# Graph network: the preparation reordered, and the first four groups of rows gathered in it

### Which function is being tuned?

```python
# x [50000, 128], src and dst [25000] (edges sorted by dst), edge_attr [25000, 96]
def scatter_mean(x_t, src, dst, n):
    agg = segment_sum(x_t[src], dst, num_segments=n)
    deg = segment_sum(ones_like(dst), dst, num_segments=n)
    return agg / clip(deg, 1.0)[:, None]

def L0(x0, src, dst):
    x = relu(layer_norm(scatter_mean(x0 @ W1 + b1, src, dst, n), g1, be1))
    x = relu(layer_norm(x + scatter_mean(x @ W2 + b2, src, dst, n), g2, be2))
    return x @ Wo + bo + x0

def L1(x, dst, edge_attr, u):
    e = segment_sum(edge_attr, dst, n) / maximum(cnt, 1.0)
    h = concatenate([x, e, u[0]], 1) @ V1 + c1
    h = relu(batch_norm(h) * gamma + beta)      # moments over the 50000 nodes
    return h @ V2 + c2

x = layernorm(x + L0(x, src, dst))
out = layernorm(x + L1(x, dst, edge_attr, u))
```

### What does the change do?

Sources and destinations are loaded into SBUF from the inputs and no longer from the padded scratch copies; the ends of the last row are set by VectorE beforehand. The scratch copies are still made, for the rows of tiles used by the search. VectorE casts the sources first, TensorE turns them, and `src_idx` is ready ahead of all else. GpSimd gathers groups 0 to 3 by it into `xg_a`, which now lives outside stage A, and between group 0 and group 1 does small steps that it did before. VectorE's other work is reordered: degrees, then biases, then the search tables last. `neg_first` is made by VectorE from two columns instead of by a select on GpSimd, and the unused `src_col` is gone. In stage A the pipeline of gathers starts with group 4.

```diff
+        xg_a = [fills.enter_context(nc.sbuf_tensor(f"xg_a{b}", [P, TG, D], f32)) for b in range(NB)]
+        gat_a = sems("a_rows_gathered")
...
                 def _(sp):
+                    sp.wait_ge(tails_ok, 2)
+                    sp.dma_start(dst_t[0:FULL, :], rows(dst[0:FULL * 2 * P])).then_inc(dst_in, 16)
+                    sp.dma_start(dst_t[FULL:TQ, 0:TAIL], line(dst[FULL * 2 * P:E])).then_inc(dst_in, 16)
+                    sp.wait_ge(tails_ok, 3)
+                    sp.dma_start(nxt_t[0:FULL, :], rows(dst[1:FULL * 2 * P + 1])).then_inc(dst_in, 16)
+                    sp.dma_start(nxt_t[FULL:TQ, 0:TAIL - 1], line(dst[FULL * 2 * P + 1:E])).then_inc(dst_in, 16)
                     sp.dma_start(be1_bc[:, :], bcast(be1)).then_inc(be1_in, 16)
...
                 def _(pool):
...
+                    pool.wait_ge(idx_ok, 1)
+                    for b in range(NB):
+                        for j in range(TG):
+                            at = b * TG + j
+                            pool.indirect_dma_start(xg_a[b][:, j, :], None, x[:, :],
+                                                    bass.IndirectOffsetOnAxis(ap=src_idx[:, at:at + 1], axis=0)
+                                                    ).then_inc(gat_a[b], 16)
+                        if b == 0:
+                            pool.memset(part_is[:, :], 1.0).then_inc(g_step, 1)
...
+                            pool.memset(ones[:, :], 1.0)
+                            pool.memset(fill_ye[:, :, D:YW], 0.0)
 
                 @block.scalar
                 def _(act):
+                    act.wait_ge(tails_ok, 1)
+                    act.dma_start(src_t[0:FULL, :], rows(src[0:FULL * 2 * P])).then_inc(src_in, 16)
+                    act.dma_start(src_t[FULL:TQ, 0:TAIL], line(src[FULL * 2 * P:E])).then_inc(src_in, 16)
+                    act.wait_ge(tails_ok, 4)
+                    act.dma_start(prv_t[1:FULL, :], rows(dst[2 * P - 1:FULL * 2 * P - 1])).then_inc(dst_in, 16)
+                    act.dma_start(prv_t[0:1, 1:2 * P], line(dst[0:2 * P - 1])).then_inc(dst_in, 16)
+                    act.dma_start(prv_t[FULL:TQ, 0:TAIL + 1], line(dst[FULL * 2 * P - 1:E])).then_inc(dst_in, 16)
                     act.dma_start(src_s[0:E], src).then_inc(copied, 16)
                     act.dma_start(dst_s[1:E + 1], dst).then_inc(copied, 16)
...
                     act.wait_ge(copied, 16 * 5)
-                    act.dma_start(src_t[:, :], rows(src_s)).then_inc(idx_loaded, 16)
-                    act.dma_start(dst_t[:, :], rows(dst_s[1:EP + 1])).then_inc(idx_loaded, 16)
-                    act.dma_start(nxt_t[:, :], rows(dst_s[2:EP + 2])).then_inc(idx_loaded, 16)
-                    act.dma_start(prv_t[:, :], rows(dst_s[0:EP])).then_inc(idx_loaded, 16)
...
                 def _(dve):
...
+                    dve.wait_ge(src_in, 32)
+                    dve.tensor_copy(src_f[:, :], src_t[:, :]).then_inc(src_f_ok, 1)
+                    dve.wait_ge(pe_step, SRC_TURNED)
+                    for j in range(2):
+                        last = dve.tensor_copy(src_idx[:, j:TILES:2], ps_i[j][:, 0:TQ])
+                    last.then_inc(idx_ok, 1)
...
-        def gather(pool, table, idx, idx_copied, rows, gat, summed, n, b, f):
+        def gather(pool, table, idx, idx_copied, rows, gat, summed, n, b, f, ahead=0):
 
             wait(pool, summed, n - NB + 1)
-            pool.wait_ge(idx_copied, n + 1)
+            pool.wait_ge(idx_copied, n + 1 - ahead)
...
                     def get(n, b, f):
-                        gather(pool, x[:, :], idx, idx_copied, xg, gat, summed, n, b, f)
-
-                    def body(t):
-                        staged(GROUPS, get, t, 3)
-                    for n in range(3):
-                        get(*unit(n))
-                    pipeline(pool, GROUPS, body)
+                        gather(pool, x[:, :], idx, idx_copied, xg, gat, summed, n, b, f, NB)
+                    pipeline(pool, GROUPS, lambda t: staged(GROUPS, get, t, NB))
...
-                    for n in range(NB + 1):
-                        indices(*unit(n))
+                    indices(*unit(NB))
```

More of the change, by code:

```diff
@@ L221, in build_gnn @@
             ps_y = ps("ps_y")
+            ps_c = ps("ps_c")
             away_i = tb("away_i", [P, 1], i32)
[L223 to L228, removed]
+            row_sign = tb("row_sign", [SROWS, 1])
+            row_half = tb("row_half", [SROWS, 1])
             be1_in = sem("be1_loaded")
             loaded = sem("weights_loaded")
-            zeroed = sem("ident_zeroed")
-            ident_ok = sem("ident_ready")
-            pads_ok = sem("pads_ready")
+            (IDENT_ZEROED, IDENT, PADS, ONES, AWAY, TILES_SET, PARTS_SET, PARTS_CUT, PARTS, HEADS_SET, COUNTS,
+             SIGNS) = range(1, 13)
+            g_step = sem("prologue_gpsimd_steps")
+            tails_ok = sem("tails_of_edges_set")
             copied = sem("edges_copied")
-            idx_loaded = sem("indices_loaded")
-            idx_f = sem("indices_float")
-            C_TURNED, C_Y, IDX_TURNED, RUNS_TURNED, CARRY_TURNED, DEG_TURNED = range(1, 7)
+            src_in = sem("sources_loaded")
+            dst_in = sem("destinations_loaded")
+            tiles_in = sem("tiles_of_destinations_loaded")
+            src_f_ok = sem("sources_float")
+            idx_ok = sem("source_indices_ready")
+            put_f_ok = sem("put_indices_float")
+            SRC_TURNED, PUT_TURNED, RUNS_TURNED, C_TURNED, CARRY_TURNED, DEG_TURNED, C_Y = range(1, 8)
             pe_step = sem("prologue_tensor_steps")
@@ L255, in build_gnn @@
             col = lambda a: a.rearrange("(p o) -> p o", o=1)
+            rows = lambda a: a.rearrange("(q n) -> q n", n=2 * P)
             bcast = lambda a: line(a).to_broadcast([P, D])
@@ L270, in build_gnn @@
             ]
+            FULL = E // (2 * P)
+            TAIL = E - FULL * 2 * P
+            TAIL_ROW = FULL // 32 * 32
+            assert FULL == TQ - 1 and 0 < TAIL < 2 * P - 1
             def store_degrees(eng, k):
@@ L283, in _ @@
                             sp.dma_start(to, frm).then_inc(early_in, 16)
-                        sp.wait_ge(idx_loaded, 16 * 12)
+                        sp.wait_ge(same_ok, 1)
+                        sp.dma_start(rows(same_s), same_u[:, :]).then_inc(same_kept, 16)
                         for to, frm in weights:
                             sp.dma_start(to, frm).then_inc(loaded, 16)
-                    sp.wait_ge(same_ok, 1)
-                    sp.dma_start(same_s.rearrange("(q n) -> q n", n=2 * P), same_u[:, :]).then_inc(same_kept, 16)
                     sp.wait_ge(c_x1, 1)
@@ L299, in _ @@
                 def _(pool):
+                    pool.memset(ident[:, :], 0.0).then_inc(g_step, 1)
+                    pool.wait_ge(g_step, IDENT_ZEROED)
+                    pool.affine_select(out=ident[:, :], in_=ident[:, :], compare_op=ALU.not_equal, fill=1.0,
+                                       base=0, pattern=[[-1, P]], channel_multiplier=1).then_inc(g_step, 1)
                     pool.memset(pad_src[:, :], 0)
                     pool.memset(pad_dst[:, :], N)
-                    pool.memset(pad_front[:, :], -1).then_inc(pads_ok, 1)
-                    pool.memset(fill_ye[:, :, D:YW], 0.0)
+                    pool.memset(pad_front[:, :], -1).then_inc(g_step, 1)
+                    pool.memset(ones_t[:, :], 1.0).then_inc(g_step, 1)
+                    pool.iota(away_i[:, :], [[1, 1]], base=NO_EDGE, channel_multiplier=1).then_inc(g_step, 1)
                     pool.memset(tile_dst[:, :, :], 0)
@@ L306, in _ @@
                     pool.memset(before_nxt[:, :, :], 1)
[L307 to L334, removed]
+                    pool.memset(before_t[:, :, :], 0).then_inc(g_step, 1)
+                    pool.wait_ge(idx_ok, 1)
[7 more added lines that the diff above has]
+                            pool.memset(part_is[:, :], 1.0).then_inc(g_step, 1)
+                            pool.wait_ge(g_step, PARTS_SET)
+                            pool.affine_select(out=part_is[:, :], in_=part_is[:, :], compare_op=ALU.is_ge, fill=0.0,
+                                               base=0, pattern=[[-2 * TG, 3]], channel_multiplier=1
+                                               ).then_inc(g_step, 1)
+                            pool.wait_ge(g_step, PARTS_CUT)
+                            pool.affine_select(out=part_is[:, :], in_=part_is[:, :], compare_op=ALU.is_ge, fill=0.0,
+                                               base=2 * TG - 1, pattern=[[2 * TG, 3]], channel_multiplier=-1
+                                               ).then_inc(g_step, 1)
+                            pool.memset(diff[:, :, P:P + 1], P / 2.0)
+                            pool.memset(row_sign[:, :], -1.0)
+                            pool.memset(row_half[:, :], 0.5).then_inc(g_step, 1)
+                            pool.wait_ge(g_step, HEADS_SET)
```

(181 more changed lines are left out.)

3 lines of the change are left out of this document (removed).

### What does the profiler show before the change?

One profiled execution on the slowest core, in us unless ns is written; L12 is line 12 of the kernel. 1 busy time (PEld: TensorE's weight loads), 2 busy tenths in 40 slices (PEclk: granted clock), 3 DMA queues, 4 the chain that ended last, 5 costly groups with the idle time before them and its releaser, 6 DMA issues. The chain is left out here.

```text
span 1623.9 us, 36823 instructions
## 1 busy us (share of the span) xinstructions
PE 1294.4 (80%) x8875; PEld 1179.4 (73%) x8875; DVE 1264.8 (78%) x4838; ACT 1114.4 (69%) x3112; POOL 701.0 (43%) x690
## 2 busy tenths in 40 slices
PE   0576676377888888877738888779999999999998
PEld 0454455277777777766637677679999999999997
DVE  5678888477677676766459999569999999999997
ACT  0455555377777777744439999648878887888887
POOL 2777777367777777777610000012222222222221
PEclk9856756588888888887659999879999999999999
DMA  3689999544444444443169999254454444544451
GB/s 94 227 293 320 318 311 311 149 124 138 134 137 138 135 134 133 130 112 113 59 251 363 345 349 349 96 195 177 179 182 170 173 180 174 181 179 170 174 181 53
DMA packets 187618, 309.81 MB, mean 191 GB/s; under 512 B 50828, under 2 KB 119150, under 8 KB 184604
## 3 DMA queue, kind: packets, MB, share of 16 engines
q1 hardware_dynamic: 152635, 239.09, 43.2%
q0 software_dynamic: 21952, 43.39, 9.2%
q10 hardware_dynamic: 12981, 26.76, 4.3%
HBM read 207.81 MB, written 106.36 MB: 193 GB/s over the span
## 5 line engine op out<-in xcount | busy, mean ns | idle before, releaser
L1527 POOL TENSOR_TENSOR hb_d<-F_d,c_bc 128x640 f32<-128x640 f32 (+1 forms) x79 | 121.3, 1536 | 665.6 <-DVE F_d L1641 665.6
L1587 ACT ACTIVATE aH_d<-psH_d,bn_shift,bn_scale 128x320 f32<-128x320 f32 x314 | 182.2, 614 | 62.7 <-ACT o_d L1610 37.5
L544 POOL DMA_INDIRECT xg_b<-x_by_slot,idx_b x196 | 187.7, 958 | 86.4 <-issue 62.9
L556 POOL DMA_INDIRECT y_e_by_node<-ye_b,pidx_b x196 | 195.4, 997 | 65.7 <-issue 63.8
L544 POOL DMA_INDIRECT xg_a<-in_x,idx_a x196 | 192.1, 980 | 72.5 <-issue 53.6
L1371 PE MATMUL psG<-H_c 128*128 128x225 f32 (+1 forms) x782 | 171.5, 367 | 56.6 <-ACT H_c L1342 56.6
L1371 PEld LDWEIGHTS psG<-H_c 128*128 128x128 f32 (+1 forms) x782 | 144.2, 192 | 83.8 <-ACT H_c L1342 54.8
L1569 PE MATMUL psO_d<-v,aH_d 128*128 128x128 f32 x1564 | 193.7, 279 | 1.1 <-ACT aH_d L1587 1.1
L1569 PEld LDWEIGHTS psO_d<-v,aH_d 128*128 128x128 f32 x1564 | 189.0, 191 | 1.6 <-issue 1.2
L1610 ACT ACTIVATE o_d<-v_d,nmr_d,r_d 128x128 f32<-128x128 f32 x391 | 159.3, 482 | 40.8 <-DVE nmr_d L1683 40.8
L1342 ACT ACTIVATE H_c<-H_c,h_s,h_r 128x128 f32<-128x128 f32 x391 | 158.6, 481 | 0.0
(11 more groups left out here) (228 smaller groups left out, 3822.6 us busy)
## 6 DMA issues: line engine op xcount, KB each, us to landing
y_e_by_node<-fill_ye SPq DMA_DIRECT2D x23, 1904.0 KB
F_c<-y_e_by_node SPq DMA_DIRECT2D x78, 560.0 KB, 4.6
F_d<-y_e_by_node SPq DMA_DIRECT2D x78, 560.0 KB, 3.9
xb_c<-in_x SPq DMA_DIRECT2D x78, 320.0 KB, 3.4
xb_d<-in_x SPq DMA_DIRECT2D x78, 320.0 KB, 2.9
out<-o_d ACTq DMA_DIRECT2D x78, 320.0 KB, 2.2
x_by_slot<-x_a SPq DMA_DIRECT2D x49, 256.0 KB, 3.0
x1r_b<-x_by_slot SPq DMA_DIRECT2D x49, 256.0 KB
```

The lines of the kernel that those rows point to most:

```text
L544: pool.indirect_dma_start(rows[b][:, j, :], None, table, bass.IndirectOffsetOnAxis(ap=idx[b][:, j:j + 1], axis=0)).then_inc(gat[b], 16)
L556: pool.indirect_dma_start(table, bass.IndirectOffsetOnAxis(ap=idx[b][:, j:j + 1], axis=0), rows[b][:, j, :], None, bounds_check=top, oob_i ...
L1527: pool.tensor_tensor(hb[b][0:pr, 0:rr, :], F[b][0:pr, 0:rr, 0:D], bc(c2_bc[0:pr, :], pr, rr), ALU.add).then_inc(hb_done, 1)
L1587: act.activation(aH[b % 2][:, k, cols], psH[k][:, 0:w], ACT.Relu, bias=bn_shift[:, k:k + 1], scale=bn_scale[:, k:k + 1]).then_inc(a_done, 1)
```

### How long did it take before?

| | |
|---|---|
| time, median of 3 runs | 1618.54 us (1618.25 to 1621.1) |
| profiled execution | 1626.34 us |
| its span | 1623.9 us |
| TensorE busy | 1294.4 us (80%) |
| VectorE busy | 1264.8 us (78%) |
| ScalarE busy | 1114.4 us (69%) |
| GpSimd busy | 701.0 us (43%) |
| gathers of stage A (L544, `xg_a`) | 196, 192.1 us busy, 980 ns each |
| gathers of stage B (L544, `xg_b`) | 196, 187.7 us busy, 958 ns each |

### What happened to the run time?

New time over old: 0.9936, so faster.

The kernel with the change takes 1609.67 us (median of 7 runs, 1605.59 to 1613.5) beside 1620.63 us before (7 runs, 1618.25 to 1622.37): ratio of the means 0.9936, interval 0.9918 to 0.9954. About 11 us are gained where 19 were forecast (21, if the forecast time of 1599.5 us is held against this median of before).

The account below looks back on a forecast made before the run. GpSimd's gathers were taken to pace stage A: 20.6 us from sixteen fewer gathers and about 1.5 from a shorter preparation, together 22, less 3 for crowded transfers, gave 19; 1618.5 - 19 = 1599.5 us, range 1594 to 1608.

Parts of the forecast that it names:

- GpSimd's issue paces stage A, and sixteen gathers fewer are worth 20.6 us: Stage A: GpSimd's gathers set the pace, 1.286 us apart; issuing 180 instead of 196 saves 20.6 us.
- Three us off for crowded transfers: Stage A: table fills run closer together, rows land later and GpSimd waits more often for free buffers, costing 3 us.
- The gathers can start near 7 us: Preparation: gathers start once sources are loaded, cast, turned and cast back, from a first load at 3.9 us plus some 2.
- The preparation ends near 31.5 us, 1.5 us sooner: Preparation: VectorE keeps nearly its 21.3 us of work without idling for the round trip, ending at 31.5 us, 1.5 earlier.
- What VectorE waits for at 17.2 us: Preparation before the change: VectorE starts on the indices at 17.2 us, when the last returns from the scratch tensors.
- The strongest way to the other side: Transfers bound stage A, which keeps 252 us; late sources make gathers hold preparation to 40 us: 1625 us; slower given 0.02.

### Why was the prediction wrong: the loads ran on one DMA engine?

The main cause of the measured outcome: gathering four groups early takes 17.7 us out of stage A, and 7.2 us of that is lost again because the preparation got longer, ending at 40.4 us instead of 33.3, as its new loads of 97 rows each run through one DMA engine. With those loads split into 96 rows and 1 row, and nothing else changed, the preparation ends at 32.1 us instead of 40.4 and the kernel takes 1601.5 us, where the change as it is takes 1612.3 on the same chip.

- **GpSimd's issue paces stage A, and sixteen gathers fewer are worth 20.6 us: right.** Stage A went from 274.3 to 256.6 us, 17.7 less, and took 254.3 us in a second profiled execution of the same kernel, 254.5 with 96 and 1 rows. With the early gathers left out it took 274.2 us, and the kernel 1628.6 us instead of 1612.3. If transfers had set the pace, the gain would have been small: sixteen gathers of 64 KB are 1 MB, which is 3.4 us at the 307 GB/s of before (an estimate).
- **Three us off for crowded transfers: not borne out.** The first execution, with 17.7 us gained, fits 20.6 less 3 by size, but the others gained 19.8 and 20.0. Nor was the reason given for it found: the DMA engines were busy 91 and 87% between 120 and 280 us, against 93 and 90% before, and GpSimd did not wait longer for buffers to be turned by TensorE. Those waits are 2.4 us in stage A, against 4.6 before, when the first one of 6.5 us is left out, which spans the end of the preparation.
- **The gathers can start near 7 us: wrong as the change stands.** The first started at 12.3 us, because the sources came at 10.5 us. The estimate took the 3.9 us at which the first load had landed before, a load of another shape, for the new load of 97 rows. With 96 and 1 rows the sources were cast at 4.0 us and the first gather started at 5.8. From its first gather to its last GpSimd took 23.6 us, about as forecast (20 and 3); its end at 35.9 us did not set the end of the preparation.
- **The preparation ends near 31.5 us, 1.5 us sooner: the step that failed.** It ended at 40.4, 8.9 us later than forecast. The sum took it that VectorE would no longer idle; it idled 8.4 us for the sources and 5.5 us more for the destinations. The destinations came at 17.5 us, no sooner than VectorE could start on the indices before (17.2). And before, VectorE did the bias work, some 7 us, ahead of the indices; now this work stands behind the destinations. Loads as late as before so give a longer preparation: 40.2 - 17.5 = 22.7 us of steps after their arrival, where there were 33.0 - 17.2 = 15.8.
- **Why the loads were late.** From 7.0 to 10.5 us the DMA engines were busy 7% and moved 24 GB/s, one engine's worth; 97 KB at that rate is 4.0 us, and the sources, destinations and next destinations share the stream: 12 us for three, which from the first bytes, between 2 and 3 us, gives 14 to 15. The destinations came at 17.5, and what takes the rest was not taken apart. With 96 and 1 rows the destinations were cast at 5.5 us. The kernel before, with its four loads of 98 rows cut to 97 and 1 from the same scratch tensors, had the loads that VectorE waits for at 33.3 us instead of 17.2, 4.0 us for each of the four, and took 1638.8 us beside 1622.6. The Trainium skill states the rule, in DMA: Bandwidth & Descriptors, section "Why a DMA increments its semaphore by 16 and not by 1": a copy issued by a sequencer is spread over the largest number of engines up to 16 that divides the slowest dimension of both sides. An estimate by that page's rule is 14 engines for 98 rows, 1 for 97 and 16 for 96. The traces agree on the one engine for 97 rows, 7% busy at 24 GB/s. With 96 rows they show 55% and 138 GB/s from 2 to 4 us, and with 98 rows 73% and 213 GB/s from 8 to 10 us, so many engines, though other transfers run there too and the counts of 16 and 14 cannot be read from them.
- **What VectorE waits for at 17.2 us: misread.** The prediction took it for the last of the indices. It was a load of a search tile, one part of which is 97 rows as well. While VectorE waited for it the DMA engines were busy 7% and moved 19 GB/s, so a load on one engine could have been seen before the change.
- **The strongest way to the other side: half of it happened.** It had the gathers hold the preparation open to 40 us because the sources came late, and stage A bound by transfers. The preparation was held open to 40 us, but by VectorE and the destinations rather than by the gathers; stage A was not bound by transfers, which is why the kernel is still faster.

The terms as measured: 17.7 gained in stage A, 7.2 lost in the preparation, together 10.6 us at the first gather of stage B (307.6 against 297.0), where the medians differ by 11.0. The kernel with 96 and 1 rows came near the forecast, 1601.5 us against 1599.5, but in part by luck. Its preparation ended at 32.1 us against the forecast 31.5, though VectorE was through at 29.9 and a gap of 2.2 us followed that the forecast did not have; and its stage A gained 19.8 us, without the 3 us taken off.

### What carries over to other kernels?

Before a load's landing time is carried over to a load of another shape, look at its row count: 97 is prime, and a load of 97 rows of 1 KB took 4 us on one engine, where a split into 96 rows and 1 gave the time back. In a profile, a long wait for DMA with the engines busy 7%, one of sixteen, and some 19 to 24 GB/s is the mark of it. When work is moved earlier, ask also what used to fill the wait that it leaves: if the wait stays, the filler comes behind it and is paid in full.

### What did the runs show of the hardware that was not expected?

- A load that runs on one engine also holds up the sequencer that issues what follows. With the loads of 97 rows one issue of SyncE behind them took 6.52 us, and the load of `be1` behind it was issued at 10.9 us; with 96 and 1 rows the same issue took 0.32 us and `be1` was issued at 3.6. In the kernel before with its loads cut to 97 rows and 1, four issues of ScalarE took 3.90 to 4.29 us each, about the time of one such load.
- With 96 and 1 rows VectorE's last step ends at 29.9 us and GpSimd's last gather instruction at 29.5, but stage A starts at 32.1. What fills these 2.2 us was not found (the rows of the last gather are in transfer until about 30.5 us); in the change as it is VectorE's last step and the start of stage A stand 0.3 us apart.
